# Graph layer on one core: edge windows of 88 and 80 nodes in place of 64, and another index stage

### What does this kernel compute?

```python
agg = segment_sum(edge_attr, dst, num_segments=N)      # [50000, 128]
h = maximum(layernorm(x), 0.0)
h = concatenate([h, agg], axis=-1)                     # [50000, 256]
h = relu(h @ W1 + b1)
h = relu(h @ W2 + b2)
h = h @ W3 + b3
out = x + layernorm(h) * gamma + beta
```

### Which lines change?

A group is cut into six windows, four of 88 nodes and two of 80, interleaved over the four rows of a partition (22 or 20 quads of nodes), so that the sums lie in PSUM in the order in which they are used. Edge starts are multiples of 4. In the index stage all windows stand in one row of bounds, in tiles of 128 on the partitions; five indirect loads gather from `dst` itself, and the table in DRAM is gone. The work is done in two parts: the first 256 bounds, then the rest. The edges of the first four groups are loaded as soon as the first part's starts are there, before the branch to the fast path. ScalarE makes the centred weights that VectorE made. GpSimd issues its first loads of `x` before it makes the identity.

```diff
-WIN_NODES = 64
-WINS = GROUP // WIN_NODES
-BLOCK = 16
+WIN_QUADS = (22, 22, 22, 22, 20, 20)
+WINS = len(WIN_QUADS)
+WIDE = WIN_QUADS.count(WIN_QUADS[0])
+QUADS = max(WIN_QUADS)
+WIN_COLS = ROWS * QUADS
+BLOCK = 4
...
-            for r0, r1 in ((0, rows), (rows, TABLE)):
-                src = bass.AP(dst.tensor, BLOCK * r0, [[BLOCK, r1 - r0], [1, P]])
-                sp.dma_start(dst_table[r0:r1, :], src).then_inc(s_table, 16)
...
+            sp.wait_ge(s_ix, IX_STARTS[0])
+            for g in range(EDGE_BUFS):
+                load_windows(Turn(g, g, 0))
...
-            pool.wait_ge(s_table, 32)
-            pool.wait_ge(s_ix, BLOCKS_FOUND)
-            for w in range(WINS):
-                pool.indirect_dma_start(
-                    out=dst_win[:, w, :], out_offset=None, in_=dst_table[:, :],
-                    in_offset=bass.IndirectOffsetOnAxis(ap=block_i[:, w:w + 1], axis=0)) \
-                    .then_inc(s_win[w // 4], 16)
+            for part in range(2):
+                pool.wait_ge(s_ix, IX_ROWS[part])
+                for k in TILE_PARTS[part]:
+                    n = TILE_ROWS[k]
+                    pool.indirect_dma_start(
+                        out=dst_win[0:n, k, :], out_offset=None, in_=dst_flat,
+                        in_offset=bass.IndirectOffsetOnAxis(ap=row_i[0:n, k:k + 1], axis=0)) \
+                        .then_inc(s_win[k], 16)
...
+            act.wait_ge(s_weights, 16 * WEIGHT_LOADS)
+            act.activation(w1_hi[:, :, :], w1[:, :, :], ACT.Copy).then_inc(s_split, 1)
+            act.activation(mean_scratch[:, 0, :], w3s[:, :], ACT.Copy, scale=-1.0 / D,
+                           accum_out=w3_neg_mean[:, :]).then_inc(s_means, 1)
...
-                act.activation(by_window(agg_hi[:, t.ring(PAIR), :]), sums(t), ACT.Copy).then_inc(s_agghi, 1)
+                act.activation(agg_hi[:, t.ring(PAIR), :], agg_ps[t.ring(PAIR)][:, :], ACT.Copy).then_inc(s_agghi, 1)
...
-                dve.tensor_tensor(by_window(agg_lo[:, t.ring(PAIR), :]), sums(t),
-                                  by_window(agg_hi[:, t.ring(PAIR), :].bitcast(F32)),
-                                  ALU.subtract).then_inc(s_agglo, 1)
+                dve.tensor_tensor(agg_lo[:, t.ring(PAIR), :], agg_ps[t.ring(PAIR)][:, :],
+                                  agg_hi[:, t.ring(PAIR), :].bitcast(F32), ALU.subtract).then_inc(s_agglo, 1)
...
                     normalise(at(2))
                     if is_first(at(2)):
-                        subtract_bounds(1)
+                        copy_first_located()
+                    make_one_hot(at(2))
+                    if is_first(at(2)):
+                        for k in range(1, TILES):
+                            subtract_bounds(k)
+                    if is_first(at(1)):
                         copy_located()
-                    make_one_hot(at(2))
...
-            for b in range(BOUNDS):
-                pe.matmul(agg_ps[0][0:GROUPS, b:b + 1], past_first[:, :, b], run_blocks_col[0:DST_PARTS, :],
-                          start=True, stop=False)
-                last = pe.matmul(agg_ps[0][0:GROUPS, b:b + 1], past_block[:, :, b], ones_bf_col[0:RUN_BLOCKS, :],
-                                 start=False, stop=True)
-            last.then_inc(s_rank, 1)
...
+            pe.wait_ge(s_ix, IX_PAST[0])
+            rank_rows(agg_ps[0], 0)
+            rank_along(h1_ps, 0)
+            pe.wait_ge(s_ix, IX_PAST[1])
+            rank_along(h2_ps, 1)
+            pe.wait_ge(s_ix, IX_FALLS)
+            pe.matmul(agg_ps[1][0:1, 0:1], ones_col[:, :], falls_any[:, :], start=True, stop=True).then_inc(s_falls, 1)
+            rank_rows(y_ps[1], 1)
...
-                for w in range(WINS):
-                    last = pe.matmul(agg_ps[t.ring(PAIR)][:, w * WIN_NODES:(w + 1) * WIN_NODES],
-                                     edges[:, t.ring(EDGE_BUFS), w, :], one_hot[:, t.ring(PAIR), w, :],
+                sums = agg_ps[t.ring(PAIR)][:, :].rearrange("p (r q) -> p r q", r=ROWS)
+                hots = one_hot[:, t.ring(PAIR), :, :].rearrange("p w (r c) -> p w r c", r=ROWS)
+                q = 0
+                for w, n in enumerate(WIN_QUADS):
+                    last = pe.matmul(sums[:, :, q:q + n], edges[:, t.ring(EDGE_BUFS), w, :], hots[:, w, :, 0:n],
                                      start=True, stop=True)
+                    q += n
...
-                keep_clock_up(14)
-                turn_dst(0)
+                turn_dst(range(0, 1), y_ps[0])
                 keep_clock_up(6)
```

More of the change, by code:

```diff
@@ L82, in gnn_layer @@
     assert E % DST_PARTS == 0 and RUN % BLOCK == 0 and GROUPS <= P
-    assert N <= 1 << 16 and RUN_BLOCKS < 1 << 8
+    assert N <= 1 << 16 and RUN_BLOCKS <= P
     LAST_BLOCK = (E - P) // BLOCK
-    TABLE = LAST_BLOCK + 1
-    BOUNDS = WINS + 1
     SPAN = P // BLOCK
+    assert sum(WIN_QUADS) == P and len(set(WIN_QUADS[WIDE:])) == 1 and (E - P) % BLOCK == 0
+    FULL_BOUNDS = LAST * WINS
+    LAST_FIRST = FULL_BOUNDS + 1
+    BOUNDS = LAST_FIRST + WINS + 1
+    WINDOWS = BOUNDS - 1
+    TILES = -(-WINDOWS // P)
+    TILE_ROWS = [min(P, WINDOWS - P * k) for k in range(TILES)]
+    EARLY_TILES = 2
+    EARLY = EARLY_TILES * P
+    LATE = BOUNDS - EARLY
+    assert EARLY < FULL_BOUNDS and max(EARLY, LATE) <= 512
     GEN_BATCHES = RUN // GEN_COLS
@@ L137, in gnn_layer @@
         next_f = sb("next_f", [DST_PARTS, 1])
-        bound_row = sb("bound_row", [DST_PARTS, GROUPS, BOUNDS])
+        bound_row = sb("bound_row", [DST_PARTS, BOUNDS])
         block_hi = sb("block_hi", [DST_PARTS, RUN_BLOCKS], BF16)
         block_lo = sb("block_lo", [DST_PARTS, RUN_BLOCKS], BF16)
[L141 to L152, removed]
+        past_first = sb("past_first", [DST_PARTS, BOUNDS], BF16)
+        run_pick = sb("run_pick", [DST_PARTS, BOUNDS], BF16)
+        past_block = sb("past_block", [RUN_BLOCKS, BOUNDS], BF16)
+        start_f = sb("start_f", [1, BOUNDS])
+        start_i = sb("start_i", [1, GROUPS * WINS], I32)
+        row_f = sb("row_f", [P, TILES])
+        row_i = sb("row_i", [P, TILES], I32)
+        bound_col = sb("bound_col", [P, TILES])
+        too_far = sb("too_far", [1, WINDOWS])
         falls = sb("falls", [DST_PARTS, RUN])
-        bad = sb("bad", [P, 2])
+        falls_any = sb("falls_any", [P, 1])
+        far_any = sb("far_any", [1, 1])
         bad_i = sb("bad_i", [1, 1], I32)
[L156 to L159, removed]
+        dst_win = sb("dst_win", [P, TILES, P], I32)
+        dst_rel = sb("dst_rel", [P, TILES, P])
+        dst_loc = sb("dst_loc", [P, GROUPS * WINS])
         x_in = sb("x_in", [P, X_BUFS, GROUP])
@@ L203, in gnn_layer @@
         s_ident0 = sem("ident_cleared")
-        s_prep = sem("weights_prepared")
+        s_means = sem("weight_means")
+        s_prep = sem("weights_centred")
         s_split = sem("w1_split")
         s_ix = sem("index_steps")
+        s_boundps = sem("bounds_turned")
         s_pick = sem("blocks_picked")
         s_rank = sem("ranks_counted")
-        s_win = [sem(f"dst_windows_loaded{i}") for i in range(2)]
+        s_falls = sem("falls_summed")
+        s_win = [sem(f"dst_windows_loaded{k}") for k in range(TILES)]
         s_rel = sem("dst_rel_ready")
         s_turned = sem("dst_turned")
-        s_badsum = sem("bad_summed")
+        s_loc = sem("dst_loc_ready")
         s_x = [sem(f"x_loaded{i}") for i in range(X_BUFS)]
@@ L319, in general_turns @@
             turn(Turn(LAST, general=True))
-        IX_DONE = 17
-        BLOCKS_FOUND = 12
-        PREPARED = 6
+        IX_CLEAR = 1
+        IX_PICK = (5, 7)
+        IX_PAST = (8, 10)
+        IX_FALLS = 11
+        IX_ROWS = (13, 22)
+        IX_STARTS = (15, 20)
+        IX_DONE = 18
+        PREPARED = 2
+        PARTS = (slice(0, EARLY), slice(EARLY, BOUNDS))
+        TILE_PARTS = (range(0, EARLY_TILES), range(EARLY_TILES, TILES))
         block = ctx.enter_context(nc.Block())
@@ L345, in _, with is_hoisted, load_windows @@
                 sp.dma_start(tile[:, :], bass.AP(src.tensor, 0, [[0, P], [1, P]])).then_inc(s_weights, 16)
[L346 to L350, removed]
+            def is_hoisted(t):
+                return isinstance(t.g, int) and t.g < EDGE_BUFS
+            def load_windows(t):
+                first = t.g * WINS
                 _, starts = nc.values_load_multi_w_load_instructions(
-                    start_i[0:1, bass.ds(t.g, 1), :].rearrange("o g w -> o (g w)"), engines=[sp.engine],
+                    start_i[0:1, bass.ds(first, WINS)], engines=[sp.engine],
                     min_val=0, max_val=E - P, skip_runtime_bounds_check_because="the index stage keeps starts within 0 and E - P")
@@ L356, in load_edges @@
                         .then_inc(s_e[t.ring(EDGE_BUFS)], 16)
+            def load_edges(t):
+                if not there(t) or is_hoisted(t):
+                    return
+                wait_count(sp, s_aggps, t.g - EDGE_BUFS + 1)
+                load_windows(t)
+            sp.wait_ge(s_ix, IX_STARTS[0])
```

(175 more changed lines are left out.)

105 lines of the change are left out of this document (27 added, 78 removed).

### Where does the old version spend its time?

The page is one execution under the profiler, slowest core; times in us unless marked ns, Lnnn a source line. Parts: engine busy times, 40 slices in busy tenths (PEclk is TensorE's granted clock), DMA queues, the critical chain, the costliest instruction groups (busy, mean ns, idle before and its releaser), DMA issues.

```text
span 576.8 us, 17424 instructions
## 1 busy us (share of the span) xinstructions
PE 547.0 (95%) x3594; PEld 458.8 (80%) x3595; DVE 496.8 (86%) x2008; ACT 493.0 (85%) x1668; POOL 366.9 (64%) x410
## 2 busy tenths in 40 slices
PE   4699999999999999999999999999999999999990
PEld 3268888888888888888888888888888888888770
DVE  4688898899899889889889999989899899988952
ACT  1049999999999999999999999999999999999881
POOL 4566666666676676676666666666666666667431
PEclk9999999999999999999999999999999999999995
DMA  7346666666666666676666666666666666666311
GB/s 228 86 135 199 194 197 201 203 198 204 189 209 198 195 202 191 192 207 184 192 208 190 188 190 200 193 205 195 189 198 196 192 196 194 198 194 206 102 39 51
DMA packets 133575, 105.65 MB, mean 183 GB/s; under 512 B 16385, under 2 KB 120876, under 8 KB 133552
## 3 DMA queue, kind: packets, MB, share of 16 engines
q1 hardware_dynamic: 117696, 53.86, 33.3%
q0 software_dynamic: 15856, 51.53, 27.8%
HBM read 79.73 MB, written 27.20 MB: 185 GB/s over the span
## 4 chain that ended last, share of the span: by engine, by line
PE 91%; DVE 1%; ACT 1%; POOL 1%; issue 1%; DMA 0%; ACTq 0%; POOLq 0%
PE agg_ps L930 30%; PE h_ps L953 15%; PE y_ps L963 15%; PE h_ps L943 8%; PE h_ps L945 8%; PE h_ps L944 8%; PE x_ps L919 7%; POOL dst_win L407 1%; DMA dst_win<-dst_table,block_i 0%; DVE x_hat L745 0%; ACT squares L546 0%; DVE dst_loc L698 0%; POOL result L290 0%; PE h_ps L889 0%; DVE result L790 0%
## 5 line engine op out<-in xcount | busy, mean ns | idle before, releaser
L290 POOL TENSOR_TENSOR result<-result,x_keep 128x512 f32<-128x512 f32 x97 | 122.5, 1263 | 105.9 <-DVE result L790 105.9
L930 PE MATMUL agg_ps<-one_hot,edges 128*128 128x64 f32 x1568 | 186.1, 272 | 0.6 <-DVE one_hot L771 0.6
L930 PEld LDWEIGHTS agg_ps<-one_hot,edges 128*128 128x128 f32 x1568 | 182.8, 192 | 1.2 <-DVE one_hot L771 1.2
L437 POOL TENSOR_TENSOR x_keep<-x_in,beta_all 128x512 f32 (+1 forms) x98 | 129.8, 1325 | 18.5 <-DVE x_hat L745 8.7
L963 PEld LDWEIGHTS y_ps<-w3c,h 128*128 128x128 f32 x784 | 102.8, 191 | 48.1 <-issue 45.9
L790 DVE SCALAR_TENSOR_TENSOR result<-y_ps,rstd,gamma_all 128x128 f32<-128x128 f32 x392 | 110.1, 343 | 2.2
L953 PE MATMUL h_ps<-h,w2s 128*128 128x512 f32 x196 | 105.6, 620 | 0.1
L963 PE MATMUL y_ps<-w3c,h 128*128 128x128 f32 x784 | 103.4, 275 | 1.4 <-ACT y_ps L538 1.4
L546 ACT ACTIVATE squares<-y_ps 128x128 f32<-128x128 f32 x392 | 102.1, 280 | 0.0
L763 DVE TENSOR_TENSOR agg_lo<-agg_ps,agg_hi 128x512 fp32r<-128x512 f32 x98 | 67.8, 691 | 39.5 <-ACT agg_hi L515 39.5
L295 POOL DMA_DIRECT2D out_dram<-result x97 | 54.7, 564 | 61.3 <-POOL result L290 47.1
(11 more groups left out here) (100 smaller groups left out, 753.2 us busy)
## 6 DMA issues: line engine op xcount, KB each, us to landing
edges<-in_edge_attr_dram SPq DMA_DIRECT2D x784, 64.0 KB, 2.2
x_in<-in_x_dram POOLq DMA_DIRECT2D x98, 256.0 KB, 3.4
out_dram<-result POOLq DMA_DIRECT2D x97, 256.0 KB, 2.6
dst_table<-in_dst_dram SPq DMA_DIRECT2D x1, 1552.0 KB
dst_i<-in_dst_dram SPq DMA_DIRECT2D x1, 195.3 KB
out_dram<-result SPq DMA_DIRECT2D x1, 168.0 KB
w<-in_L_gnn_W_dram SPq DMA_DIRECT2D x2, 64.0 KB, 5.6
dst_win<-dst_table,block_i POOLq DMA_INDIRECT x8
```

The source lines that it names most:

```text
L290: eng.tensor_tensor(r, r, kept(t), ALU.add).then_inc(s_out, 1)
L437: pool.tensor_tensor(kept(t), x_in[:, t.ring(X_BUFS), :].rearrange("p (r f) -> p r f", r=ROWS), beta_all[:, :].unsqueeze(1).to_broadcast([ ...
L930: last = pe.matmul(agg_ps[t.ring(PAIR)][:, w * WIN_NODES:(w + 1) * WIN_NODES], edges[:, t.ring(EDGE_BUFS), w, :], one_hot[:, t.ring(PAIR), ...
```

### How long did it take before?

| what | value |
|---|---|
| median of three runs | 581.85 us |
| span of the profiled execution | 576.8 us, its own time lies within the 578.03 to 582.57 us of the three |
| TensorE busy | 547.0 us (95%), 3594 instructions |
| VectorE busy | 496.8 us (86%) |
| ScalarE busy | 493.0 us (85%) |
| GpSimd busy | 366.9 us (64%) |
| DMA | 105.65 MB, mean 183 GB/s |
| chain that ended last | PE 91%; window sums alone 30% |
| edge loads | 784 of 64.0 KB, 2.2 us from issue to landing |

### What did the forecast say?

The prediction took TensorE to bound the steady part, with ScalarE next at about 5.05 us a turn. From 581.85 us it took 31 us for the turns and 8 us for the start: 543 us, range 534 to 555 us.

### Did it help?

Run time went down by 5.1%.

The changed kernel takes 551.79 us (median of four runs, 550.34 to 552.23), against 580.11 us for the kernel before beside it (578.03 to 582.57). The ratio is 0.949, with a 95% interval of 0.9454 to 0.9526: 28 us faster.

A forecast was written before the change was run, and what follows sets the result against it.

The forecast's parts named there:

- TensorE bounds the turn, and an instruction of 88 columns costs no more than one of 64: Steady part, window sums: twelve instructions in place of sixteen take 0.44 us from TensorE's 5.37 us turn, leaving 4.93 us.
- The start gives 8 us: Before the steady part: gathers issue at about 11 us, edge loads about 13, first window sum 22 to 24; 8 us counted.
- ScalarE takes over at about 5.05 us a turn, so 0.32 us come off, 31 us in all: Steady part: ScalarE is the next limit after TensorE, saving 0.32 us a turn, 31 us over some 97 turns.
- VectorE has 4.91 us a turn and gets 3% more one-hot columns: Steady part: VectorE's work in a turn, 4.91 us plus 3% more one-hot columns, set beside ScalarE's limit of about 5.05 us.
- Three engines this close lose a little to each other: Steady part: TensorE, ScalarE and VectorE, near one another in time per turn, cost each other a little; no size given.
- Some window does not fit, and the general path is taken: Strongest way to slower: an 88-node window's edges exceed its 128, about 42,000 us; slower by over 1% had chance 0.05.

### Why was the prediction right in its direction and range, and gave the steady part too much?

The main cause of the measured outcome: the change takes four of sixteen weight-load-and-multiply instructions out of each group's window sums, on TensorE, which bounded the kernel at 5.39 us a turn. That is worth 21.6 us: with two of the six products done twice, and all else as changed, the kernel took 573.4 us in place of 551.8 us. The other 8 us are the shorter start. About 14 us more would have come with the same change, had a ring of VectorE and GpSimd not closed at 5.18 us a turn: with one small VectorE instruction (neg_mean, 128x2) moved behind the scalings of the result the kernel took 538.2 us.

- **TensorE bounds the turn, and an instruction of 88 columns costs no more than one of 64: right.** The mean duration is 273 ns against 272, and in the kernel with sixteen of them they stand 0.109 us apart, against the 0.11 us taken. Doing two products twice brought the turn back from 5.18 to 5.40 us.
- **The start gives 8 us: right in size.** The first layer 1 moved from 34.45 to 26.32 us, 8.1 us; the first window sum from 30.78 to 22.13 us, where 22 to 24 was forecast; the gathers to 12.15 us (about 11 forecast), the edge loads to 13.77 us (about 13). Which of the start's edits gave how much, no run separates.
- **ScalarE takes over at about 5.05 us a turn, so 0.32 us come off, 31 us in all: this is the step that failed.** The turn fell by 0.20 us to 5.18, and 97 turns gave 19.6 us. It was not ScalarE that held it: with its copy of the bias b3 cut to a quarter the kernel took 550.5 us, and the 0.32 us saved in a turn reappeared as idle time. The kernel with neg_mean moved does reach 5.05 us a turn, but not by ScalarE either: with the short copy of b3 besides, it stayed at 5.05. That this is the forecast number is luck.
- **VectorE has 4.91 us a turn and gets 3% more one-hot columns: the number under the failed step.** The forecast took the durations of the old trace as fixed. VectorE's busy time went from 182.49 to 196.95 us in 200, with hardly any work added. neg_mean went from 0.18 to 0.40 us in the mean, because the turn got shorter while GpSimd's string did not: when the scaling ends, GpSimd adds the result, issues the store, and then does its x_keep add (x and beta, kept for the residual). The next neg_mean now came while the 1.28 us of that add were still running, and ended 0.02 to 0.03 us behind it in every turn between 100 and 500 us. With the x_keep add cut to a quarter, and VectorE's order untouched, neg_mean took 0.13 us and the kernel 537.8 us. Because the scaling comes right behind neg_mean and releases GpSimd again, the wait repeats in every turn instead of being made up for. The sign stood in the old trace: the 0.18 us were a mean of about 0.13 us in most turns and 0.25 to 0.44 us in 23 of 74, again ended just behind x_keep, and there TensorE's longer turn hid it.
- **Three engines this close lose a little to each other: right as a guess, but not sized.** It had no mechanism and no share in the sum. What it came to were 0.13 us a turn, 13.6 us between the medians. That 551.8 us still lies inside 534 to 555 us is owed to the width of the range.
- **Some window does not fit, and the general path is taken: it did not happen.** The time could not be 551.8 us on that path, which was put at about 42,000 us.

The Trainium skill, "SBUF — State Buffer", section "SBUF: two separate sides", says that VectorE and GpSimd share one pair of SBUF ports as an exclusive lock: a VectorE instruction with two SBUF inputs and a GpSimd instruction that reads SBUF can't run together, and the one that comes second waits until the first is over. By that rule neg_mean, which reads mean_var and rstd, must end just behind x_keep, however little it does, and the traces agree: it ends 0.02 to 0.03 us behind it, and takes 0.13 us where x_keep is over. That the ports are what is waited for is the page's word; the runs show that it is GpSimd's add, that no semaphore stands between the two, and what it costs.

What stays open is the limit at 5.05 us, which three kernels reached in different ways (neg_mean moved; the same with ScalarE relieved; the x_keep add cut). In the second of them ScalarE is idle 25.6 us in 400 and the turn is the same, so ScalarE alone is not it. Busy time does not decide between the others: with neg_mean moved TensorE has 199.18 of 200 us, ScalarE 196.39 and VectorE 194.41. The order in time speaks for VectorE. In each of the three kernels layer 1 starts 0.10 us behind the end of VectorE's agg_lo, the least distance that occurs, in 58 of 78 turns between 100 and 500 us; and from the first product of layer 3 to that layer 1 TensorE takes 0.94 us in the mean, where it took 0.82 us as it set the turn. No run relieved VectorE there, so this is read and not shown.

### What carries over to other kernels?

When the bounding engine is relieved, don't stop at the next engine's busy time: that time was measured at the old spacing. Look for pairs on VectorE and GpSimd that stand close together in the old timeline (here the end of GpSimd's x_keep add at 305.48 and neg_mean's start at 305.46), move them by the time to be saved, and see which then overlap. Ask for the spread of a short instruction and not only for its mean: neg_mean had a median of 131 ns and a longest of 443 in the kernel before. Then ask whether the delayed instruction releases the one that delays it, because here such a ring cost its wait in every turn. If an engine's busy time grows though its work did not, compare the mean durations of its unedited instructions, and match the ends of the stretched one with the other engines' ends to find its partner; a swap of two calls may be the whole cure (here 13.6 us).

### What did the runs show of the hardware?

A wait of VectorE for GpSimd without a semaphore is counted as busy time and not as idle: neg_mean, a 128x2 instruction of 0.13 us, was recorded with 0.37 to 0.63 us in the changed kernel, and the view of waits has no row for it. So VectorE at 98% busy (196.95 of 200 us) was in part waiting.
